# Graph network kernel: layer three's two weight products moved ahead of its neighbour sum

**Trace summary.** One profiled execution on the slowest core, in us unless ns is written; L12 is line 12 of the kernel. 1 busy time (PEld: TensorE's weight loads), 2 busy tenths in 40 slices (PEclk: granted clock), 3 DMA queues, 4 the chain that ended last, 5 costly groups with the idle time before them and its releaser, 6 DMA issues. The chain is left out here.

```text
span 2481.4 us, 49369 instructions
## 1 busy us (share of the span) xinstructions
PE 1863.2 (75%) x12384; PEld 1624.2 (65%) x12384; DVE 1993.1 (80%) x8196; ACT 1393.1 (56%) x3699; POOL 1604.0 (65%) x1662
## 2 busy tenths in 40 slices
PE   0000788989886788888878999999999566666665
PEld 0000677878775677777767888888888455566555
DVE  7987766666664666666667999999999699999999
ACT  3688344444442232222233666666666689898987
POOL 2011777777775777777757776666663577777774
PEclk9999999999998999999998999999999699998999
DMA  6686688888886888888877888888888488787876
GB/s 197 211 283 238 205 256 245 263 256 256 252 256 183 248 257 253 253 258 252 257 230 204 264 260 251 252 253 254 252 253 238 138 206 208 206 208 203 210 200 179
DMA packets 596345, 579.67 MB, mean 234 GB/s; under 512 B 78763, under 2 KB 556581, under 8 KB 596032
## 3 DMA queue, kind: packets, MB, share of 16 engines
q1 hardware_dynamic: 402272, 337.58, 45.0%
q0 software_dynamic: 52672, 109.59, 20.2%
q10 hardware_dynamic: 141120, 129.32, 15.2%
HBM read 369.23 MB, written 207.75 MB: 233 GB/s over the span
## 5 line engine op out<-in xcount | busy, mean ns | idle before, releaser
L635 POOL DMA_INDIRECT rows<-tab,idx x1215 | 1194.0, 983 | 558.0 <-issue 310.3
L852 PE MATMUL bank<-mask,rows 128*128 128x128 f32 (+1 forms) x3528 | 642.0, 319 | 182.7 <-DMA rows<-tab,idx 159.9
L852 PEld LDWEIGHTS bank<-mask,rows 128*128 128x128 f32 x3528 | 542.1, 194 | 256.7 <-issue 137.7
L1268 DVE TENSOR_TENSOR sage<-bank,sage 128x256 f32<-128x256 f32 x588 | 247.2, 420 | 383.8 <-PE bank L852 382.0
L722 ACT ACTIVATE sage<-bank,b_col 128x256 f32<-128x256 f32 x392 | 185.9, 474 | 571.5 <-PE bank L878 570.7
L635 POOL DMA_INDIRECT rows<-tab_c,idx x405 | 388.2, 959 | 181.7 <-issue 108.8
L1248 DVE TENSOR_SCALAR mask<-iota,dcol 128x256 f32<-128x256 f32 (+1 forms) x1215 | 415.3, 371 | 0.1
L953 PE MATMUL bank<-ident,mask 128*128 128x128 f32 x784 | 138.0, 302 | 159.2 <-ACT mask L782 158.6
L1274 DVE TENSOR_TENSOR sage<-sage 128x256 f32<-128x256 f32 x588 | 247.2, 420 | 1.6 <-DMA sage<-inv_d 1.3
L1279 DVE SCALAR_TENSOR_TENSOR sage<-sage 128x256 f32<-128x256 f32 x588 | 242.8, 413 | 4.6 <-ACT sage L722 4.6
L877 PE MATMUL bank<-sage,wcat 128*128 128x256 f32 x784 | 236.7, 384 | 0.0
(11 more groups left out here) (219 smaller groups left out, 3359.6 us busy)
## 6 DMA issues: line engine op xcount, KB each, us to landing
sage<-inv_d SPq DMA_DIRECT2D x588, 128.0 KB
turned<-sage ACTq DMA_DIRECT2D x392, 128.0 KB
tab<-sage ACTq DMA_DIRECT2D x392, 128.0 KB
sage<-turned SPq DMA_DIRECT2D x392, 128.0 KB, 4.0
tab_c<-sage ACTq DMA_DIRECT2D x196, 132.0 KB
own_w<-tab_c SPq DMA_DIRECT2D x196, 132.0 KB, 2.7
tab<-sage SPq DMA_DIRECT2D x49, 512.0 KB, 3.4
xin<-tab SPq DMA_DIRECT2D x196, 128.0 KB
```

Source lines behind the costliest of these rows:

```text
L635: eng.indirect_dma_start(out=rows[:, s.win[w], 0:width], out_offset=None, in_=table, in_offset=bass.IndirectOffsetOnAxis(ap=idx[:, s.w + w ...
L852: m = eng.matmul(to[:, a:b], rows[:, s.win[w], 0:D], mask[:, s.mw[w], c:c + b - a], start=(w == 1), stop=(w == 2))
L1268: eng.tensor_tensor(agg_t[:, o.r, :], ps[:, 0:TILE], own_t[:, o.v, :], ALU.add).then_inc(S["sum_v"], 1)
```

**Timings so far.**

| what | value |
|---|---|
| median of 3 runs | 2480.31 us (2474.58 to 2480.49) |
| the profiled execution | 2483.16 us, its span 2481.4 us |
| busy TensorE / weight loads | 1863.2 us (75%) / 1624.2 us (65%) |
| busy VectorE | 1993.1 us (80%) |
| busy ScalarE | 1393.1 us (56%) |
| busy GpSimd | 1604.0 us (65%) |
| HBM traffic | 233 GB/s over the span |

**Computes.**

```python
def sage_conv(h, Wl, b, Wr):
    agg = jax.ops.segment_sum(h[src], dst, num_segments=N) * inv_deg
    return agg @ Wl.T + b + h @ Wr.T
h = jax.nn.leaky_relu(sage_conv(x, Wl1, bl1, Wr1), NEG_SLOPE)
for i in range(Wlh.shape[0]):
    h = jax.nn.leaky_relu(sage_conv(h, Wlh[i], blh[i], Wrh[i]), NEG_SLOPE)
...
h = jnp.maximum(_layernorm(x, axis=-1), 0.0)
x = x + _L0_gnn_ref(h, ...)
h = jnp.maximum(_layernorm(x, axis=-1), 0.0)
x = x + _L1_gnn_ref(h, ...)      # h @ W, attention scores, softmax over dst, sum, bias
```

**Change tried.** Layer three is rewritten with its products first. In stage two TensorE no longer transposes the layer's output h2: it multiplies it by both weight matrices of layer three, and VectorE writes two things from PSUM. `table_rows` makes `new_h`, the left product plus the bias, which is stored as the table's rows; `weigh` makes `w_out`, degree times the right product plus `new_h`, which goes into `turned`. In stage three TensorE adds these own rows by a product with the identity, and the neighbours' rows by products with the masks as weights, so the sum comes out with nodes on partitions; after ScalarE's copy VectorE applies the leaky ReLU and multiplies by 1/degree while it adds `x`. VectorE's adding of the own part and its broadcast 1/degree, TensorE's weight products and bias product, and the 1/degree loads fall away in stage three, as do stage two's copy on ScalarE and the splitting of the bias into three bf16 parts between the stages. `x1b` becomes a ring of four, the lags of stage three become shorter, PSUM is dealt out anew (stage two's products have two banks in place of three), and some loads and stores of 1 KB pieces become 512 B pieces or the other way round.

```diff
+        w_out = sage[:, 6656:8448].rearrange("p (v j d) -> p v j d", v=OWN, j=2)
         act = sage[:, 3840:4352].rearrange("p (b j d) -> p b j d", b=2, j=2)
         x1 = sage[:, 4352:5376].rearrange("p (r j d) -> p r j d", r=RING, j=2)
-        x1b = sage[:, 5376:5888].rearrange("p (b j d) -> p b j d", b=2, j=2)
+        x1b = sage[:, 1792:2816].rearrange("p (r j d) -> p r j d", r=RING, j=2)
...
+        deg_n = sb("deg_n", [P, 4, HALF])
+        inv_n = sb("inv_n", [P, 4, HALF])
...
-        ps_agg = [None, bank[0:2], bank[0:3], bank[0:2]]
-        ps_zz = [None, bank[3:5], bank[3:6], bank[3:5]]
+        ps_agg = [None, bank[0:2], bank[0:3]]
+        ps_zz = [None, bank[3:5], bank[3:5]]
         ps_own = [bank[2], bank[5]]
+        ps_deg = bank[2]
         ps_n = bank[6:8]
-        ps_g = [bank[2], bank[5]]
+        ps_p = bank[5:8]
+        ps_y = bank[0:4]
+        ps_g = bank[4:6]
...
+        def of_node(a, t):
+
+            u, q = t // 2, t % 2
+            return [a[:, 2 * q + j, u:u + 1] for j in range(2)]
...
-                    eng.dma_start(xin[:, s.r, :, :], pair_rows(x, s.t)).then_inc(ld, 16)
+                    eng.dma_start(xin[:, s.r, :, :], node_rows(x, s.t)).then_inc(ld, 16)
...
+                    if ph < LAYERS:
+                        wait(eng, S["t_v"], kept(ph, g.t, RING))
+                        eng.dma_start(inv_b[:, g.r, :], inv_d[g.t, :].partition_broadcast(P)
+                                      ).then_inc(S[f"il{g.r}"], 16)
+                    else:
+                        wait(eng, S["x1_v"], g.t - RING + 1)
+                        load_x(g)
 
                 def phase(s):
                     for g in ahead(s, 5):
...
                             eng.dma_start(xin[:, g.r, :, :], pair_rows(tab[0], g.t)).then_inc(S[f"x_ld{g.r}"], 16)
                     if ph == 1 and s.t == 0:
                         eng.wait_ge(S["deg_v"], 1)
-                        eng.dma_start(inv_d[:, :].rearrange("(u q) e -> u (q e)", q=2),
-                                      deg[:, :, :].rearrange("u q e -> u (q e)")).then_inc(S["inv_st"], 16)
+                        eng.dma_start(inv_d[:, :].rearrange("(u q) e -> u q e", q=2), in_tile[:, :, 0:TILE]
+                                      ).then_inc(S["inv_st"], 16)
                         eng.wait_ge(S["inv_st"], 16)
+                    o = s.at(-4)
+                    if ph == LAYERS and o.there:
+                        eng.wait_ge(S["x1b_v"], o.t + 1)
+                        eng.dma_start(pair_rows(x1_d, o.t), x1b[:, o.r, :, :]).then_inc(S[f"stx{o.r}"], 16)
                     for g in ahead(s, 2):
                         if g.there:
                             load(g)
-                    g = s.at(-2)
-                    if ph == LAYERS and g.there:
-                        wait(eng, S["x1_v"], g.t - RING + 1)
-                        load_x(g)
-                    o = s.at(-6)
-                    if ph == LAYERS and o.there:
-                        eng.wait_ge(S["x1b_v"], o.t + 1)
-                        eng.dma_start(pair_rows(x1_d, o.t), x1b[:, o.b, :, :]).then_inc(S[f"stx{o.b}"], 16)
                 if ph == LAYERS:
-                    eng.wait_ge(S["oc_a"], NG)
-                steps(eng, 6 if ph == LAYERS else 0, phase)
+                    eng.wait_ge(S["ot_done"], NG)
+                steps(eng, 4 if ph == LAYERS else 0, phase)
...
-                    eng.dma_start(x1c[:, g.n, :, :], node_rows(x1_d, g.t)).then_inc(S[f"cx{g.n}"], 16)
+                    eng.dma_start(x1c[:, g.n, :, :], pair_rows(x1_d, g.t)).then_inc(S[f"cx{g.n}"], 16)
...
-            def store_t(o, ph, done):
-
-                eng.wait_ge(done, max(ph - 1, 0) * NG + o.t + 1)
-                eng.dma_start(turned[ph % 2][o.t * P:(o.t + 1) * P, :], new_t[:, o.v, :]).then_inc(S[f"sq{o.v}"], 16)
-
-            def store_h(o, ph, done):
-
-                eng.wait_ge(done, max(ph - 1, 0) * NG + o.t + 1)
-                eng.dma_start(pair_rows(tab[ph % 2], o.t), new_h[:, o.r, :, :]).then_inc(S[f"st{o.r}"], 16)
+            def store_t(o, ph):
+
+                if ph == 1:
+                    eng.wait_ge(S["l_v"], o.t + 1)
+                    of = new_t[:, o.v, :]
+                else:
+                    eng.wait_ge(S["w_v"], o.t + 1)
+                    of = w_out[:, o.v, :, :].rearrange("p j d -> p (j d)")
+                eng.dma_start(turned[ph % 2][o.t * P:(o.t + 1) * P, :], of).then_inc(S[f"sq{o.v}"], 16)
+
+            def store_h(o, ph):
+
+                eng.wait_ge(S["n_cp"], (ph - 1) * NG + o.t + 1)
+                to = pair_rows(tab[1], o.t) if ph == 1 else node_rows(tab[0], o.t)
+                eng.dma_start(to, new_h[:, o.r, :, :]).then_inc(S[f"st{o.r}"], 16)
...
                     o = s.at(-8)
                     if o.there:
 
-                        eng.wait_ge(S["tr_done"], ka + o.t + 1)
-                        wait(eng, S[f"st{o.r}"], 16 * ((ph - 1) * (NG // RING) + o.uses(RING)))
-                        eng.activation(new_h[:, o.r, :, :], pair(ps_n[o.b], D, D), ACT.Copy).then_inc(S["n_cp"], 1)
-                        store_t(o, ph, S["l_v"])
+                        if ph == 1:
+                            eng.wait_ge(S["tr_done"], o.t + 1)
+                            wait(eng, S[f"st{o.r}"], 16 * o.uses(RING))
+                            eng.activation(new_h[:, o.r, :, :], pair(ps_n[o.b], D, D), ACT.Copy).then_inc(S["n_cp"], 1)
+                            store_t(o, ph)
                     if s.at(-9).there:
-                        store_h(s.at(-9), ph, S["n_cp"])
+                        store_h(s.at(-9), ph)
+                    if ph > 1 and s.at(-9).there:
+                        store_t(s.at(-9), ph)
...
-                o = s.at(-4)
+                o = s.at(-1)
                 if o.there:
 
-                    eng.wait_ge(S["dense_done"], ka + o.t + 1)
+                    eng.wait_ge(S["agg_done"], ka + o.t + 1)
                     wait(eng, S["x1_v"], o.t - 1)
-                    eng.activation(act[:, o.b, :, :], pair(ps_zz[LAYERS][o.b], D, D), ACT.Copy).then_inc(S["z_a"], 1)
-                if s.at(-5).there:
-                    norm_scale(s.at(-5), NSG + s.t - 5)
-                o = s.at(-6)
+                    eng.activation(act[:, o.b, :, :].rearrange("p j d -> p (j d)"), ps_y[o.t % len(ps_y)][:, 0:TILE],
+                                   ACT.Copy).then_inc(S["z_a"], 1)
+                o = s.at(-3)
                 if o.there:
                     wait(eng, S["tr_done"], ka + o.t - 1)
                     norm(o, NSG + o.t, h_c[:, o.b, :, :], x1, o.r)
-                o = s.at(-8)
+                if s.at(-2).there:
+                    norm_scale(s.at(-2), NSG + s.t - 2)
+                o = s.at(-5)
                 if o.there:
 
                     eng.wait_ge(S["tr_done"], ka + o.t + 1)
                     wait(eng, S["wg_done"], o.t - 1)
                     eng.activation(h_t[:, o.b, :], ps_n[o.b][:, 0:TILE], ACT.Copy).then_inc(S["ht_cp"], 1)
-                o = s.at(-10)
+                o = s.at(-7)
                 if o.there:
 
                     eng.wait_ge(S["wg_done"], o.t + 1)
                     eng.wait_ge(S[f"st{o.r}"], 16 * ((LAYERS - 1) * (NG // RING) + o.uses(RING)))
                     eng.activation(g_c[:, o.r, :, 0:D + 2], pair(ps_g[o.b], D + 2, TILE), ACT.Copy
                                    ).then_inc(S["g_cp"], 1)
-                o = s.at(-11)
+                o = s.at(-8)
                 if o.there:
                     eng.wait_ge(S["g_cp"], o.t + 1)
-                    eng.dma_start(pair_rows(tab_c, o.t), g_c[:, o.r, :, :]).then_inc(S[f"st{o.r}"], 16)
+                    eng.dma_start(node_rows(tab_c, o.t), g_c[:, o.r, :, :]).then_inc(S[f"st{o.r}"], 16)
             eng.wait_ge(S["one_v"], 1)
-            steps(eng, 11, phase_3)
+            steps(eng, 8, phase_3)
...
-                        wait(eng, S["n_cp"], kept(ph, o.t, 2))
-                        for j in range(2):
-                            m = eng.transpose(ps_n[o.b][:, j * P:(j + 1) * P],
-                                              new_t[:, o.v, :].rearrange("p (n j) -> p j n", j=2)[:, j, :],
-                                              ident[:, :])
+                        if ph == 1:
+                            wait(eng, S["n_cp"], kept(ph, o.t, 2))
+                            for j in range(2):
+                                m = eng.transpose(ps_n[o.b][:, j * P:(j + 1) * P],
+                                                  new_t[:, o.v, :].rearrange("p (n j) -> p j n", j=2)[:, j, :],
+                                                  ident[:, :])
+                        else:
+                            wait(eng, S["w_v"], o.t - len(ps_p) + 1)
+                            for j in range(2):
+                                m = eng.matmul(ps_p[o.t % len(ps_p)][:, j * TILE:(j + 1) * TILE], new_t[:, o.v, j * P:(j + 1) * P],
```

(153 more changed lines are left out.)

27 lines of the change are left out of this document (10 added, 17 removed).

**Predicted.** Gathers were taken to bound stage two, full TensorE and VectorE stage three; after the change, TensorE stage two and gathers stage three. 2480 + 47 - 100 - 8 = 2419 us; predicted 2420, range 2385 to 2465.

**Effect.** The kernel now needs 3.9% less time.

The changed kernel takes 2381.93 us (median of 4 runs, 2380.17 to 2382.75) against 2479.59 us before (4 runs, 2474.58 to 2480.49): a ratio of 0.9609, interval 0.9593 to 0.9626. It is 98 us faster. The profiled execution took 2382.72 us with a span of 2381.0 us. Busy times after: TensorE 1759.4 us (74%), weight loads 1551.8 (65%), VectorE 2042.3 (86%), ScalarE 1324.0 (56%), GpSimd 1590.5 (67%).

What follows compares the result with a forecast made beforehand.

Steps and rivals of the forecast that it cites:

- Stage three goes to the gathers' pace, 100 us less, and 8 us for shorter lags and the bias splitting: Stage three: VectorE about 2.35 us, TensorE about 2.4, gathers' 2.61 sets pace, 100 us less; between stages 8 us less.
- TensorE at 99% and VectorE at 97% are both full in stage three: Stage three before the change: a tile takes 3.15 us, with TensorE 99% busy and VectorE 97%, both full.
- TensorE needs 2.16 us a tile in stage two before, so with 0.65 more it comes to 2.8 us, passes the gathers and costs 47 us: Stage two: new products replacing transposes raise TensorE from 2.16 to 2.8 us; expected 2.85 us a tile, 47 us more.
- GpSimd's gathers set the pace of stage two before: Stage two before: GpSimd's gathers set 2.61 us a tile; TensorE waits for gathered rows, VectorE for TensorE.
- VectorE comes to 2.55 us in stage two and stays below: Stage two: VectorE, busy 1.69 us a tile, gains three operations and comes to 2.55 us, below TensorE's 2.8.
- ScalarE's lost copy is worth nothing: Stages two and three: ScalarE has slack in both, so losing its copy changes nothing.
- The feared case: Stage two rises to 3.15 us (+106), stage three stays at 2.9 (-49): 2530 us; chance of a slower kernel 0.09.

**Why the kernel became faster, and where the prediction missed.**

The kernel became 98 us faster because stage three, the third averaging layer, went from 641 to 534 us while stage two, which took over its weight products, went only from 529 to 538 us. Stage three had been held by VectorE at 3.17 us a tile of 256 nodes, and TensorE, at 2.90, would have held it next. The change takes two 256-column operations from VectorE and all weight products and the bias product from TensorE, and after it GpSimd's gathers of table rows hold the stage at 2.62 us. Three runs on the kernel before show that order: without the leaky ReLU on VectorE it took 51 us less, without TensorE's bias and own-part products nothing less (ratio 0.9998), without both 92 us less. Without its gathers the changed kernel's stage three fell by another 52 us, with VectorE repeating every 2.37 us.

Step by step:

- **Stage three goes to the gathers' pace, 100 us less, and 8 us for shorter lags and the bias splitting.** Right: 107 us measured, 98 between the stage's first and last neighbour sum and 9 in its end, which with the shorter lags takes 14.0 us where it took 22.9. Of the bias splitting nothing is to be seen: the change from stage two to three, where it stood, became 3 us longer, also through TensorE's longer steps there, and its share was not tried apart. The expected pace was 2.61 us, the measured one 2.62. That VectorE's expected need of 2.35 us came so near the measured 2.37 is partly luck: the prediction took 0.71 us from its busy time of 3.06, but the distances of its starts fell by 0.80 from 3.17.
- **TensorE at 99% and VectorE at 97% are both full in stage three.** Only VectorE was. TensorE's 99% busy hid a need of 2.90 us in a period of 3.17: with VectorE's leaky ReLU left out, TensorE ran back to back at 2.90. The forecast did not depend on it, since both lose enough.
- **TensorE needs 2.16 us a tile in stage two before, so with 0.65 more it comes to 2.8 us, passes the gathers and costs 47 us.** This is the term that was mis-sized, and it is the whole error. What was added is right: by the starts of its instructions the new products take 0.86 us and the transposes took 0.23, so 0.63 more. The base was wrong. TensorE's busy time of 2.16 us a tile also contained the pipeline's end before each wait and its start after it, together 0.23 us (0.13 us as a mean over the tiles), and some 0.05 us a tile (an estimate from 17 us of spells at half the clock in 460 us); back to back, one record right behind the other, it needed 1.97 to 1.98 us. With the stage's gathers left out, the kernel before fell by 136 us, with a tile every 1.98 us. So 1.98 + 0.63 = 2.61 us, just at the gathers' pace; the stage went from 2.62 to 2.65 us a tile and grew by 9 us in place of 47. The 38 us between them are the distance from the predicted 2420 to the measured 2382. Two more runs bear it out: four more TensorE records of 256 columns a tile in stage two of the kernel before cost 45 us, not the 82 that a base of 2.16 us would give, and two more in the changed kernel cost 77 us, nearly their full 84.
- **GpSimd's gathers set the pace of stage two before.** Right: their removal gave 136 us, 124 of them between the first and the last sum.
- **VectorE comes to 2.55 us in stage two and stays below.** Right in its consequence. It is busy 2.49 us a tile (94%) there, but with some 0.3 us a tile taken from it (ScalarE copying the stored rows without the bias) the kernel took 2385.01 us, no less.
- **ScalarE's lost copy is worth nothing.** Not contradicted: with a like copy, without the bias, back on ScalarE the kernel took those same 2385.01 us. The residual's ring of four is worth nothing either: with a ring of two the kernel took 2383.06 us. Pieces of 1 KB in place of 512 B for x and both tables gave 2383.51 us.
- **The feared case**, 2530 us with TensorE and VectorE waiting for each other over two PSUM banks, did not occur. In 400 us of stage two TensorE's sums waited 3.7 us, 0.2 of them for VectorE, and stage three ran at 2.62 us and not at 2.9.

The Trainium skill has the warning that fits the missed step: "Perfetto Trace Analysis", section "Identifying the Most-Contended Engine", says that the busy time of matmuls is a poor measure of how near TensorE is to its limit, because they are pipelined. The trace agrees: 99% busy stood at a need of 2.90 in 3.17 us (92%), and 83% busy at 1.98 in 2.61 us (76%). The page offers the share of the weight loads as one of two better measures. Here that share was 89% in the changed stage two, where extra products cost nearly their full time, and 73% in the same stage before. It does not reach 100% at the limit: with the gathers left out of the kernel before, TensorE never paused and the share was 92% (277.15 of 300 us). So it has to be compared with such a stretch before it tells the room.

The end of stage two grew, too: from the end of its last gather to the first of the next stage it is 20.5 us, where it was 16.8, and a step of the drain takes TensorE 1.73 us (starts at 1299.35 and 1301.08 us) where it took 1.09 (1292.20 and 1293.29). With shorter lags in stages one and two the changed kernel took 2377.50 us, about 5 us less.

**What to carry to other kernels.**

When work is to be moved onto an engine that waits now and then, take its need from the distances of the starts where it runs back to back, not from its busy share: the busy share counts the pipeline's end at every wait. Where two engines both look full, cut one at a time; here one cut gave 51 us, the other nothing, both together 92. Work that moves from a stage held by its engines into one held by its gathers is nearly free up to the gathers' pace; here it brought TensorE just to that pace, and the stage became 0.03 us a tile slower.

**What the runs showed of the hardware.**

- A float32 product with 256 moving columns has two records; by the distance of starts it takes 0.43 us, though its two records together show 0.59 to 0.60 us busy (the granted clock was 1.00 there). A pair of records of 128 columns takes 0.24 us (shown as 0.40).
- A VectorE operation on 128 x 256 float32 shows 0.41 us but its successor starts 0.33 to 0.34 us after it; the two halves of 128 columns in `weigh` show 0.60 us together. The Trainium skill, "Perfetto Trace Analysis", section "Optimizing Scalar/DVE Operations", says that the acknowledgement of the write overlaps with the next instruction, which these distances agree with.
- The gathers of 128 rows of 512 B went out every 1.25 us by the median (0.94 us and 0.30 of issue) and every 1.26 to 1.28 us by the mean in the stages that they held, whether VectorE was 65% busy (stage two before) or 96% (stage three after), and whether the DMA engines' share was 0.85 or 0.92. Whether the 0.30 us are paid per instruction, no run shows.
